# A decoder of eight stages: weights loaded one stage ahead into two shared lanes, the router's first rows normalised in attention 1, and 23 expert tiles

**Trace summary.** The page is one execution under the profiler, slowest core; times in us unless marked ns, Lnnn a source line. Parts: engine busy times, 40 slices in busy tenths (PEclk is TensorE's granted clock), DMA queues, the critical chain, the costliest instruction groups (busy, mean ns, idle before and its releaser), DMA issues. The chain is left out here.

```text
span 3040.8 us, 39486 instructions
## 1 busy us (share of the span) xinstructions
PE 2791.8 (92%) x15410; PEld 1637.0 (54%) x15410; DVE 1567.6 (52%) x2597; ACT 1101.4 (36%) x1448; POOL 619.3 (20%) x787
## 2 busy tenths in 40 slices
PE   6999997986899998799989999899999899999999
PEld 3445443553233322366668888545555467776555
DVE  4667775884788888433111111267776444453322
ACT  2444444541555655312112222134444343331110
POOL 1334334431123221100400000212110122220000
PEclk8899999998999999899999999989999899999999
DMA  6325222101011111210135555435233100000000
GB/s 89 48 36 71 30 29 71 47 1 44 29 52 52 38 36 36 87 56 14 55 120 181 182 183 182 84 42 64 43 51 43 60 2 23 11 1 7 14 14 21
DMA packets 152814, 171.04 MB, mean 56 GB/s; under 512 B 25916, under 2 KB 139324, under 8 KB 152636
## 3 DMA queue, kind: packets, MB, share of 16 engines
q1 hardware_dynamic: 147672, 154.28, 22.1%
q0 software_dynamic: 4992, 14.69, 1.5%
HBM read 88.42 MB, written 25.17 MB: 37 GB/s over the span
## 5 line engine op out<-in xcount | busy, mean ns | idle before, releaser
L963 DVE TENSOR_REDUCE a1Mx<-ps 128x2 f32<-128x1024 f32 x256 | 306.4, 1211 | 49.1 <-PE ps L756 44.6
L843 ACT ACTIVATE a1Pt<-ps 128x1024 f32<-128x1024 f32 x256 | 256.6, 1022 | 162.8 <-PE ps L734 162.6
L963 DVE TENSOR_REDUCE a0Mx<-ps 128x4 f32<-128x512 f32 (+2 forms) x192 | 197.3, 1039 | 84.6 <-PE ps L716 83.3
L963 DVE TENSOR_REDUCE a2Mx<-ps 128x4 f32<-128x512 f32 (+2 forms) x192 | 197.2, 1040 | 72.3 <-PE ps L716 72.2
L843 ACT ACTIVATE a0Pt<-ps 128x1024 f32<-128x1024 f32 (+1 forms) x192 | 164.0, 879 | 109.7 <-PE ps L739 108.2
L843 ACT ACTIVATE a2Pt<-ps 128x1024 f32<-128x1024 f32 (+1 forms) x192 | 164.1, 880 | 105.4 <-PE ps L716 105.4
L2358 ACT ACTIVATE e_hT<-ps,e_b 128x256 f32<-128x256 f32 x192 | 80.5, 470 | 300.7 <-PE ps L2322 300.7
L2331 PE MATMUL ps<-e_w,e_hT 128*128 128x256 f32 x768 | 172.2, 382 | 12.2 <-ACT e_hT L2358 12.2
L716 PE MATMUL ps<-mask_q,identb 128*128 128x128 bf16 (+2 forms) x704 | 176.8, 251 | 0.0
L2322 PE MATMUL ps<-e_xsT,e_w 128*128 128x256 f32 x768 | 171.4, 382 | 2.4 <-DMA e_w<-L_ffn_W 2.4
L2331 PEld LDWEIGHTS ps<-e_w,e_hT 128*128 128x128 f32 x768 | 143.9, 190 | 36.7 <-ACT e_hT L2358 18.1
(11 more groups left out here) (325 smaller groups left out, 5091.2 us busy)
## 6 DMA issues: line engine op xcount, KB each, us to landing
e_w<-L_ffn_W SPq DMA_DIRECT2D x48, 1024.0 KB, 7.4
a0Q<-a0parts SPq DMA_DIRECT2D x64, 128.0 KB, 4.2
a0K<-a0parts SPq DMA_DIRECT2D x64, 128.0 KB, 5.8
a1Q<-a1parts SPq DMA_DIRECT2D x128, 64.0 KB, 2.6
a1K<-a1parts SPq DMA_DIRECT2D x128, 64.0 KB, 2.6
a2Q<-a2parts SPq DMA_DIRECT2D x64, 128.0 KB, 4.2
a2K<-a2parts SPq DMA_DIRECT2D x64, 128.0 KB, 5.5
sorted_rows<-x0zeros SPq DMA_DIRECT2D x8, 768.0 KB, 4.0
```

The costliest lines, as they stand in the source:

```text
L843: nc.scalar.activation(to[:, hs[0]:hs[-1] + 1, 0:w], unit_view(bank, len(hs), w), ACT.Exp, scale=1.0 / math.sqrt(HD)).then_inc(A["exp_done ...
L963: nc.vector.reduce_max(cols, unit_view(bank, len(hs), w), AX.X).then_inc(A["max_done"], 1)
```

**Timings so far.**

- median of 3 runs: 3041.82 us (3031.96 to 3045.12)
- the profiled execution: 3042.4 us, span 3040.8 us, mean granted clock 0.967 of 2.4 GHz
- TensorE busy: 92% of the span
- VectorE, ScalarE, GpSimd busy: 52%, 36%, 20%

**Task.**

```python
x = x + _L0_attn_ref(_layernorm(x), ...)    # causal attention, 16 heads           stage a0
x = x + _L0_xattn_ref(_layernorm(x), ...)   # attention on the context             stage x0
x = x + _L0_ffn_ref(_layernorm(x), ...)     # attention, then experts and an MLP   stages a1, mlp, experts
x = x + _L1_attn_ref(_layernorm(x), ...)    # causal attention with ALiBi          stage a2
x = x + _L1_xattn_ref(_layernorm(x), ...)   # gated attention on the context       stage x1
x = x + _L1_ffn_ref(_layernorm(x), ...)     # SwiGLU                               stage swiglu
```

```python
probs = jax.nn.softmax(xt @ gate_w, axis=-1)
expert_idx = jnp.argmax(probs, axis=-1)
he = jax.nn.gelu(jnp.einsum('etd,edf->etf', xe, W1) + b1[:, None, :], approximate=False)
ye = jnp.einsum('etf,efd->etd', he, W2) + b2[:, None, :]
rm = jax.nn.gelu(xt @ rW1 + rb1, approximate=False) @ rW2 + rb2
```

**Change tried.** Two lanes are allocated for the whole program, and the weights of successive stages take turns in them (`tiles_of`). A stage gets its weights as views of a lane and, as `next_loads`, the loads for the stage after it, which its SyncE issues in the course of its own work: a0, a1 and a2 behind a step of batch 4, x0 at scores of batch 4, experts after the last tile's loads. a0 still loads its own. The waits for weights at the start of x0, a1 and a2 go; in the mlp w2, some biases and tables are still loaded in the stage (and waited for at row 1's copy), in x1 wqT, wv and wo (waited for at the first fold, and later). Row 0 of the router is read back in a1 into the lane and normalised by VectorE in the last batch (`next_rows`). x0's look-ahead moves from batch 7 to batch 6. The mlp's warming matmuls go from 40 to 4, and experts runs a loop of 11 pairs and one tile.

```diff
 MT_N = 24
-assert MT_N >= B * S // MT_ROWS + E - 1
+MT_USED = B * S // MT_ROWS + E - 1
+assert MT_USED <= MT_N and MT_USED % 2 == 1
...
         def weights_are_in(W, sp, n):
-            sp.wait_ge(s["weights_loaded"], W.take(s["weights_loaded"], n))
+            if n:
+                sp.wait_ge(s["weights_loaded"], W.take(s["weights_loaded"], n))
...
+        lanes = [sb(ctx, "lane0", [P, 3336]), sb(ctx, "lane1", [P, 2392])]
+        def tiles_of(lane):
+            at = {"n": 0}
+            def tile(*shape):
+                n = math.prod(shape)
+                at["n"] += n
+                assert at["n"] <= lane.shape[1]
+                flat = lane[:, at["n"] - n:at["n"]]
+                return flat if len(shape) == 1 else flat.rearrange("p (a b) -> p a b", b=shape[1])
+            return tile
...
+        def load_next(sp, loads, sem):
+            for dst, src in loads:
+                sp.dma_start(dst, src).then_inc(sem, 16)
...
# attention
-                        if ahead and b + 2 == B:
+                        if ahead and b + 2 == B or next_rows is not None and b + 1 == B:
                             extra = [("next_stats",), ("next_rstd",), ("next_apply",)]
...
+                                if next_loads and (b, s_) == (4, 8):
+                                    step("load_next")
...
+                            elif kind == "load_next":
+                                if norm_twice:
+                                    sp.wait_ge(A["kept_out"], 16)
+                                load_next(sp, next_loads, A["next_in"])
...
+                        if next_loads:
+                            sp.wait_ge(A["next_in"], 16 * len(next_loads))
...
+                                if next_rows is not None:
+                                    dve.wait_ge(A["next_in"], 16 * len(next_loads))
                                 for t in range(QT):
-                                    last = nc.vector.bn_stats(stats[:, t, :], x_tile(0, t))
+                                    last = nc.vector.bn_stats(stats[:, t, :],
+                                                              x_tile(0, t) if next_rows is None else next_rows[:, t, :])
...
# cross_attention (x0)
-                        if b == B - 1:
+                        if b == B - 2:
                             step(("next_stats", "next_apply")[t % 2], t // 2)
...
-                        load_ctx(0)
-                        n = load(sp, wk[:], wk_d.rearrange("(k p) n -> p k n", p=P))
...
-                        weights_are_in(W, sp, n)
-                        sp.sem_inc(C["bias_in"], 1)
-                        sp.dma_start(wo[:], wo_d.rearrange("(k p) n -> p k n", p=P)).then_inc(C["wo_in"], 16)
                         load_ctx(1)
...
+                            if kind == "scores" and arg == (4, 2):
+                                load_next(sp, next_loads, C["next_in"])
...
-                                if n == 1:
-                                    pe.wait_ge(s["w_pe"], W.take(s["w_pe"]))
-                                    W.settle()
                                 pe.wait_ge(C["ctxT_done"], n)
...
# gated_cross_attention (x1)
-                        load_pair(0)
-                        n = load(sp, wk[:], wk_d.rearrange("(k p) n -> p k n", p=P))
-                        n += load(sp, wqT[:], wqT_d.rearrange("(c p) n -> p c n", p=P))
+                        n = load(sp, wqT[:], wqT_d.rearrange("(c p) n -> p c n", p=P))
                         weights_are_in(W, sp, n)
...
                             elif kind == "fold_k":
                                 p, i = arg
+                                if n == 1:
+                                    pe.wait_ge(s["w_pe"], W.take(s["w_pe"]))
+                                    W.settle()
...
-                        act.wait_ge(s["w_act"], W.take(s["w_act"]))
-                        W.settle()
                         def exp_of(n):
...
# mlp_and_route
-                        for j in range(2):
-                            load_row(j, j)
-                        n = load(sp, w1[:], a["L0_ffn_rW1"].rearrange("(k p) n -> p k n", p=P))
-                        n += load(sp, w2[:], a["L0_ffn_rW2"].rearrange("(k p) n -> p k n", p=P))
+                        sp.sem_inc(s["xl_loaded0"], 16)
+                        load_row(1, 1)
+                        n = load(sp, w2[:], a["L0_ffn_rW2"].rearrange("(k p) n -> p k n", p=P))
...
-                        keep_warm(0, 40)
+                        keep_warm(0, 4)
...
+                                if kind == "norm" and steps == front and i == 0:
+                                    dve.wait_ge(s["xl_loaded0"], W.take(s["xl_loaded0"], 16))
+                                    dve.sem_inc(s["xn_ready"], 1)
+                                    dve.sem_inc(s["xh_ready"], 1)
...
-                                    if steps == front and i == 0:
+                                    if steps == front and i == 1:
                                         dve.wait_ge(s["w_dve"], W.take(s["w_dve"]))
...
# experts
-                    with eng.Fori(0, MT_N // 2 - 1) as j:
+                    with eng.Fori(0, MT_USED // 2) as j:
                         turn(j, steps)
-                    turn(MT_N // 2 - 1, [steps[0], steps[1][:2] + steps[1][3:]])
+                    turn(MT_USED // 2, [steps[0][:2] + steps[0][3:], []])
...
+                        load_tile(MT_USED // 2, 0)
+                        W.settle()
+                        load_next(sp, next_loads, s["next_in"])
+                        sp.wait_ge(s["next_in"], 16 * len(next_loads))
```

More of the change, by code:

```diff
@@ new lines, in attention_weights @@
+        def attention_weights(wqk_d, wv_d, wo_d, qk_bias_d=None, v_bias_d=None, o_bias_d=None, ln_scale_d=None,
+                              ln_bias_d=None):
+            tile = tiles_of(lanes[1])
+            w = {"wqk": tile(DC, 2 * D), "wv": tile(DC, D), "wo": tile(2, D), "qk_bias": tile(4), "v_bias": tile(4, HD),
+                 "o_bias": tile(D), "ln_s": tile(DC), "ln_b": tile(DC)}
+            loads = [(w["wqk"][:], wqk_d.rearrange("(k p) n -> p k n", p=P))]
+            if qk_bias_d is not None:
+                loads.append((w["qk_bias"][:], qk_bias_d))
+                for j in range(4):
+                    loads.append((w["v_bias"][32 * j:32 * j + 32, :, :],
+                                  v_bias_d.rearrange("(g j c) -> j g c", g=4, j=4)[j:j + 1].broadcast_to([32, 4, HD])))
+            if o_bias_d is not None:
+                loads.append((w["o_bias"][:], broadcast_rows(o_bias_d, D)))
+            if ln_scale_d is not None:
+                loads.append((w["ln_s"][:], ln_scale_d))
+                loads.append((w["ln_b"][:], ln_bias_d))
+            loads.append((w["wv"][:], wv_d.rearrange("(k p) n -> p k n", p=P)))
+            loads.append((w["wo"][:], wo_d))
+            return w, loads
@@ L650, in _ @@
                                     last.then_inc(A["apply_done"], 1)
-                                if t == QT - 1 and last_norm and o_bias_d is not None:
+                                if t == QT - 1 and last_norm and biased:
                                     pool.wait_ge(A["apply_done"], n)
@@ L1005, in attention, with cross_weights, cross_attention @@
             nc.all_engine_barrier()
-        def cross_attention(tag, wq_d, wk_d, wv_d, wo_d, kmask_d, bias, first_kept):
+        def cross_weights(wq_d, wk_d, wv_d, wo_d, kmask_d, bias):
+            NC, J = D // P, P // HD
+            tile = tiles_of(lanes[0])
+            w = {"wq": tile(DC, D), "wk": tile(DC, D), "wv": tile(DC, D), "wo": tile(NC, D), "kmask": tile(J * SC),
+                 "bq": tile(NC), "bk": tile(NC), "bv": tile(D), "bo": tile(D), "ctx": tile(D)}
+            loads = [(w[n][:], d.rearrange("(k p) n -> p k n", p=P))
+                     for n, d in (("wq", wq_d), ("wk", wk_d), ("wv", wv_d), ("wo", wo_d))]
+            loads += [(w["kmask"][:], kmask_d), (w["bq"][:], bias[0]), (w["bk"][:], bias[1]),
+                      (w["bv"][:], broadcast_rows(bias[2], D)), (w["bo"][:], broadcast_rows(bias[3], D))]
+            loads += [(w["ctx"][half * SC:(half + 1) * SC, :], a["ctx"][0]) for half in range(2)]
+            return w, loads
+        def cross_attention(tag, w, first_kept, next_loads):
             NC = D // P
@@ L1853, in mlp_and_route @@
                 b2 = sb(st, "m_b2", [P, D])
[L1854 to L1857 removed]
+                xr = [row0, sb(st, "m_xr1", [P, QT, D])]
                 XH = sb(st, "m_XH", [P, NT, D])
@@ L2207, in mlp_and_route, with experts @@
             nc.all_engine_barrier()
-        def experts(ids):
+        def experts(ids, next_loads):
             st = ExitStack()
@@ L2335, in turn @@
                                         U.until(u, s["x_done"])
-                            for due in U.left([U_OUT] + [u for kind, _, u in steps[1] if kind == "rows"]):
```

(2 more changed lines are left out.)

202 lines of the change are left out of this document (91 added, 111 removed).

**Effect.** Change in run time: -1.3%.

The changed kernel takes 2997.85 us (median of four runs, 2990.63 to 3008.26) against 3043.47 us of the kernel before: a ratio of 0.9868 with a 95% interval of 0.9831 to 0.9904, 30 to 51 us less. The forecast was 2993. The same kernel, run again later beside the kernel before (2993.53 against 3038.92), gave 0.9865 (0.9839 to 0.9892).

What follows compares the result with a forecast made beforehand. TensorE, busy 92% of the span, was taken as the bound, with late weights paid twice: idle gap and lowered clock. Terms 15.0 + 8.6 + 9.0 + 4.5 + 11.7 + 0 = 48.8 took 3042 to 2993 us; range 2980 to 3010.

Steps and rivals of the forecast that it cites:

- its case of 2985 to 3001: Whole kernel: the time lands around the predicted 2993 us, chance 0.68.
- the prediction's own signs: Included queries near 3.7 us, x1's fold within 8 us of its border, no gap over 2 us before a1's first projection.
- Experts, -15.0: Expert tiles: tile 24 goes with everything it issues, 15.0 us off.
- a1's front, -9.0: Start of a1: SyncE releases ScalarE 7.2 us sooner and full clock gives 1.8; -9.0 us (7.2 to 10).
- x0's front, -8.6: Start of x0: keys start 5.1 us sooner, faster keys and queries give 1.0 and 2.5; -8.6 us.
- the clock does not come back: Rival: gaps close but TensorE still starts at 1.2 GHz; 8 us lost across x0, a1, x1, giving 3001; chance 0.08.
- x1's front, -11.7: Start of x1: transposes start at the border, they and the keys run faster, first fold comes 11.7 us sooner (8.8 to 12.5).
- mlp's front, -4.5: Router start: VectorE's copy no longer waits for weights, only for row 1's landing and normalisation; -4.5 us (2 to 6).
- x0's end, 0 (-4 to +7): x0's last two batches: moving the look-ahead makes VectorE enter the last batch 7 us late, and that batch gives 7 back.
- a2's front, 0: Start of a2: nobody waited for a load; 90 warming matmuls hold TensorE even if the gather lands sooner; 0.
- Loads inside the stages, 0: Next-stage loads on SyncE's queue ahead of row maxima in a0, a1 just fit the slack; 0, at worst +9 us.
- The slower rival: Loads in a0, a1, a2 delay row maxima, eating the gain from 20 us per MB; loads collide, chance 0.02.

Runs made afterwards that it cites:

- first profile: First profiled execution of the changed kernel, no further edit: 3008.26 us, its slowest; span 34.5 us less than the kernel before.
- second profile: Second profiled execution of the changed kernel, without edit, run again later: 2982.25 us, the fastest of its six.
- the fourth experiment: Changed kernel plus useless matmuls keeping TensorE busy: 10 before the last outputs of a0, a1, a2, 4 at x0's start, 8 at x1's; 2991.28 us, ratio 0.986.
- the third experiment: Changed kernel with 40 warming matmuls at the router's start in place of 4: 3003.87 us, ratio 0.9917.
- the second experiment: Changed kernel with x0's look-ahead moved back into the last batch: 3000.03 us, ratio 0.9916.
- the sixth experiment: Changed kernel with next-stage loads issued four times in a0, a1 and a2, three of them to unread memory outside the chip; executed once, 2986.33 or 3002.97 us not attributed beyond order.

**Why the prediction was right, and where it missed.**

The time came out 5 us above the forecast's, inside its case of 2985 to 3001, and behind a0 the change gave 41.2 us in one profile and 55.3 in the other, around the 48.8 of the sum. That the total came out so near is in part luck: x1's front gave 4.6 us less than forecast and x0's up to 3.0 less, x0's end, put at 0, gave 4 to 6, and a0 alone moves by 18 us from execution to execution. Of the prediction's own signs three did not come in the first profile: x0's queries took 6.03 us and not some 3.7, x1's fold stood 12.1 us behind the border and not within 8, and the gap ahead of a1's first projection was 2.16 us, just over 2.

- **Experts, -15.0:** 14.9. Read off two rows, and exact.
- **a1's front, -9.0:** 9.5 in every profile. SyncE's clearing was indeed what is left ahead of ScalarE.
- **x0's front, -8.6:** 5.6 or 8.8. The wait of 5.1 us is gone in all. The 3.5 that rest on the clock come in some executions (11.4 us long in the second profile) and not in others (14.6): in three of the eight profiles without added matmuls at the borders. The rival "the clock does not come back" was given 0.08; at this border it decides from one run to the next.
- **x1's front, -11.7 (its parts, 8.8, 0.97 and 2.16, add up to 11.9):** 7.1, the step that failed most, below even its bound of 8.8. Two assumptions were mis-sized. The rows were taken to start at the border; they start 1.99 us behind it (2387.57 to 2389.56), when ScalarE's list lets them go. And the keys were taken at 3.73 us; they took 6.48, 2.75 more. Together 4.7, the miss. The rival on the clock had nearly the right price (3.1; the fourth experiment gave back 2.6) and too small a chance: here it holds in every profile in which TensorE isn't kept busy. wqT, which the prediction feared, lands 5.8 us behind its issue, well ahead of the fold at 2399.63.
- **mlp's front, -4.5:** 4.2 and 5.1. VectorE's order is as forecast, and in the first profile row 1's landing too: VectorE starts 5.92 us behind the issue, before 5.6. That it came so near is partly chance, as the landing takes 3.8 to 6.2 us over all thirteen profiles. The Trainium skill's page SBUF — State Buffer (setup-cost knee) gave an estimate of 3.2 us for the row's 512 KB, less than any of them. The 36 dropped warming matmuls did not "cost nothing": by the third experiment 1.6 us, less the 0.7 that they would cost ahead of the first copy.
- **x0's end, 0 (-4 to +7):** -4.1 and -5.7. That VectorE would enter the last batch 7 us late was right (6.8). That the last batch gives back only 7 was wrong: it gave 10.9, and the 4 us of difference are 2.5 us less waiting and 1.6 us of faster matmuls. The lowered clock was counted against batch 6 and not in favour of the stage's end, where the kernel before had it. The second apply took 1.38 us, with no multiplication of GpSimd beside it, and 2.96 in the second experiment, where one starts 0.06 us ahead of it. That agrees with the Trainium skill, SBUF — State Buffer, section Who interferes with whom, as the prediction read it.
- **a2's front, 0:** +1.0 from its border to ScalarE's first copy (22.49 against 21.51), the same warming matmuls at the lower clock for longer. That the warming would swallow an earlier gather was right, and the reverse of it, 6.4 us for fewer matmuls, was there to be taken.
- **Loads inside the stages, 0:** right: a1's rest is as long as before (-0.6 and -0.4), and behind a0's loads TensorE waits for no row maxima. The reason was wrong. The bound priced bytes (5.0 to 7.6 us per MB); the sixth experiment shows that issues count, some 0.63 us each. And a1's 9.9 us of waits for row maxima were read as slack, where a wait says that there is none. The slower rival, with its 20 us per MB, is out: four times the bytes cost a1 and a2 nothing.

**What to carry to other kernels.**

Removing a wait at a border gives back the wait; what the lowered clock behind it costs has to be won apart, by giving TensorE work up to the moment at which the real work starts (2.6 us at x1). Count what stands ahead of an urgent small transfer on its queue in issues as well as in bytes. Warming matmuls are a length that someone fitted to the waits of the old kernel: after each change at a border, look whether they now hold the engine longer than the data does.

**What the hardware showed that was not expected.**

The same work of a0 took between 460.7 and 478.7 us up to its last turn, in twelve executions with the changed a0 or the old. In the first profile of the changed kernel a wait of 2.3 us for row maxima, from 199.2 on, was followed by a granted clock of 0.50 from 202.8 to 213.1. A difference of a few us between two kernels is therefore read from one stage, between the same entries, and not from the whole.

With four times the loads the 16 DMA engines moved 246 GB/s between 310 and 330 us, and still landed about 4 us behind their issues; what TensorE felt was SyncE's 0.6 us for each issue.
